# Middle and low part of the mixed rows' split: end of step 5 instead of end of step 3

## The diff under test

In the loop over the steps on VectorE, the call that makes the middle and the low part leaves out the mixed rows in step 3 and is made for them at the end of step 5, in every batch but the last. The operations, their operands and all other engines' programs are the same.

```diff
+MIXED_REST = 5
...
                 for name in jobs_at(b, i, "m"):
                     if name != "codes":
                         take(b, name)
-                finish(b, jobs_at(b, i, "p") + jobs_at(b, i, "m"))
+                finish(b, [name for name in jobs_at(b, i, "p") + jobs_at(b, i, "m") if name != "mixed"])
+                if i == MIXED_REST and b + 1 < B:
+                    finish(b, ["mixed"])
                 if i == 2 and b + 1 < B:
                     split_codes(b)
```

## The computation

```
xn  = layernorm(x)                                  # x: 16 x 512 x 128
out = x + attention(xn) + expert_ffn(xn)

# attention, 16 heads of 8
scores = alpha*tanh(q.k/beta) + lam*(soft_bits.soft_bits)/2 + hexc^T (sum_t w[h,t] M_t) hexc /6*gate
         # soft_bits = tanh(xn@hex_w.T), hexc = tanh(xn@q6_w.T): 6 columns each
attn   = softmax(causal(scores));  attention = (attn @ v) @ out_w.T

# ffn: each token goes to one of 8 experts (argmax of a linear layer)
y = relu(xn@W1[e].T + b1[e]) @ W2[e].T + b2[e]      # 128 -> 512 -> 128
```

## The kernel as it stood

| | before |
|---|---|
| time, median of 3 runs (lowest to highest) | 902.49 us (902.05 to 902.61) |
| profiled execution: time / span | 900.13 us / 898.2 us |
| mean granted TensorE clock | 0.924 |
| TensorE matmul busy | 723.3 us (81%) |
| ScalarE busy | 665.4 us (74%) |
| VectorE busy | 470.6 us (52%) |
| GpSimd busy | 352.8 us (39%) |
| chain that ended last | PE 56%, DVE 20%, ACT 10%, issue 7%, POOL 5%, DMA 1% |

### One profiled run, no edit

One profiled execution on the slowest core, in us unless ns is written; L12 is line 12 of the kernel. 1 busy time (PEld: TensorE's weight loads), 2 busy tenths in 40 slices (PEclk: granted clock), 3 DMA queues, 4 the chain that ended last, 5 costly groups with the idle time before them and its releaser, 6 DMA issues.

```text
span 898.2 us, 17781 instructions
## 1 busy us (share of the span) xinstructions
PE 723.3 (81%) x6278; PEld 393.6 (44%) x6278; DVE 470.6 (52%) x1111; ACT 665.4 (74%) x686; POOL 352.8 (39%) x421
## 2 busy tenths in 40 slices
PE   1454666777898989899898989898989898998666
PEld 0222232333464646455555555464646464543222
DVE  5550588673545555545545464545455555453252
ACT  1122564568887888979797988788878889798993
POOL 3549021122254443526262535353544535231231
PEclk9985676889999999999999999999999999998897
DMA  9795264175676757676766767766766576724482
GB/s 223 160 265 169 89 177 134 68 178 146 192 201 169 176 173 194 174 176 176 189 189 154 211 159 202 183 181 178 206 168 172 175 196 162 185 72 111 97 252 75
DMA packets 108106, 151.67 MB, mean 169 GB/s; under 512 B 13092, under 2 KB 77502, under 8 KB 105918
## 3 DMA queue, kind: packets, MB, share of 16 engines
q1 hardware_dynamic: 91320, 132.98, 56.0%
q0 software_dynamic: 4608, 9.45, 4.2%
q10 hardware_dynamic: 12076, 7.97, 2.9%
HBM read 106.29 MB, written 43.44 MB: 167 GB/s over the span
## 4 chain that ended last, share of the span: by engine, by line
PE 56%; DVE 20%; ACT 10%; issue 7%; POOL 5%; DMA 1%; ACTq 0%; POOLq 0%; DVEq 0%
PE pv L375 17%; PE raw L325 10%; ACT S L619 7%; PE misc L475 5%; PE pv L468 4%; PE pv L400 4%; PE misc L405 3%; DVE rest L737 3%; POOL S L1161 3%; DVE oT L812 3%; PE raw L314 3%; DVE hid L800 3%; ACT raw L607 3%; POOL hid L1161 2%; PE pv L424 2%
## 5 line engine op out<-in xcount | busy, mean ns | idle before, releaser
L619 ACT ACTIVATE S<-raw,par 128x1024 f32<-128x1024 f32 x320 | 355.6, 1111 | 138.6 <-PE raw L325 138.3
L607 ACT ACTIVATE raw<-raw 128x1024 f32<-128x1024 f32 x320 | 325.9, 1019 | 2.3 <-PE raw L314 2.3
L325 PE MATMUL raw<-QS,LK 63*128 63x512 bf16 (+3 forms) x1024 | 203.9, 311 | 35.5 <-ACT S L619 35.2
L314 PE MATMUL raw<-QS,RK 64*128 64x512 bf16 (+3 forms) x1024 | 204.4, 313 | 1.7 <-issue 1.7
L375 PE MATMUL pv<-S,V 128*9 128x512 f32 (+3 forms) x2048 | 179.0, 469 | 19.2 <-DVE hid L800 10.6
L1176 POOL TENSOR_SCALAR_AFFINE_SELECT S<-S 128x512 f32<-128x512 f32 x64 | 42.8, 668 | 355.7 <-ACT S L619 355.5
L325 PEld LDWEIGHTS raw<-QS,LK 63*128 63x128 f16 x1024 | 73.4, 96 | 164.3 <-ACT S L619 104.6
L812 DVE COPY oT<-pv 128x512 f32<-128x512 f32 x64 | 44.2, 691 | 139.3 <-PE pv L375 139.2
L1209 POOL DMA_INDIRECT y_by_token<-rows,idt x72 | 71.3, 990 | 55.5 <-DVE rows L807 40.8
L1200 POOL DMA_INDIRECT rows<-xn_by_token,gidx x72 | 71.2, 989 | 51.1 <-DVE rows L786 32.9
L375 PEld LDWEIGHTS pv<-S,V 128*9 128x9 f32 x2048 | 44.5, 91 | 81.4 <-issue 78.6
(11 more groups left out here) (222 smaller groups left out, 806.7 us busy)
## 6 DMA issues: line engine op xcount, KB each, us to landing
w<-w_transposed_b SPq DMA_DIRECT2D x72, 320.0 KB, 4.0
w<-w_transposed_b SPq DMA_DIRECT2D x72, 258.0 KB, 3.1
QS<-q_parts SPq DMA_DIRECT2D x48, 256.0 KB, 5.3
RK<-k_parts SPq DMA_DIRECT2D x48, 256.0 KB, 4.3
QS<-a_parts SPq DMA_DIRECT2D x16, 480.0 KB, 5.0
QS<-ah_parts SPq DMA_DIRECT2D x16, 480.0 KB, 7.6
q_parts<-partsQ SPq DMA_DIRECT2D x16, 384.0 KB, 2.6
k_parts<-partsK SPq DMA_DIRECT2D x16, 384.0 KB
```

The lines of the kernel that those rows point to most:

```text
L314: m = mm(raw[n % NBUF][:, col:col + T - qs], RK[b % 2][:, h, kt * P:(kt + 1) * P], QS[b % 2][0:RK_ROWS, h, qs:T], start=col // T not in ba ...
L325: yield mm(raw[n % NBUF][:, col:col + T - qs], LK[b % 2][LIN0:ROWS, kt * P:(kt + 1) * P], QS[b % 2][LIN0:ROWS, h, qs:T], start=False, stop ...
L607: nc.scalar.activation(x, x, ACT.Tanh).then_inc(t_done, 1)
L619: nc.scalar.activation(S[:, Q % 2, c, :], raw[n % NBUF][:], ACT.Exp, scale=par[:, 0:1]).then_inc(e_done, 1)
```

## On the chip

Run time went down by 3.3%.

| | before | after |
|---|---|---|
| time, median (lowest to highest), 4 runs each | 902.34 us (902.05 to 902.61) | 870.47 us (867.62 to 872.50) |
| ratio, 95% interval | | 0.9667 (0.9629 to 0.9705) |
| profiled execution: time / span | 900.13 / 898.2 us | 870.13 / 868.1 us |
| mean granted TensorE clock | 0.924 | 0.924 |
| TensorE / ScalarE / VectorE / GpSimd busy | 723.3 / 665.4 / 470.6 / 352.8 us | 710.7 / 664.1 / 459.6 / 352.5 us |

The kernel is faster by 31.9 us, nearly twice the 16.8 us that were forecast, and outside the range. The two spans differ by 30.1 us.

What follows compares the result with a forecast made beforehand. The prediction took a handover through VectorE, not TensorE's matmuls or ScalarE alone, as the bound where the change acts. 12 x 1.4 = 16.8 us off 902.5 us gave 885.7 us, range 882.5 to 891.5 us.

Steps and rivals of the forecast that it cites:

- The wait goes entirely: Steps 3 to 5, expert batches: first hidden copy starts 2.00 us earlier, so TensorE's 1.46 us wait for it vanishes.
- ScalarE follows and little is lost: Just behind that wait: ScalarE, idle 1.13 and 1.03 us there, takes up most of the gain; about 0.05 us off.
- The new place of the two operations costs nothing: On VectorE behind the second hidden copy: the pair's 1.93 us about fills the 1.92 us gap before the merge copy.
- The transfers do not matter: The later store and loads of the mixed rows have more than ten steps until they are needed.
- The sum: Twelve batches with expert work at 1.4 us each give 16.8 us, so 902.5 us becomes 885.7 us.
- The first batches: The two batches with weight preparation may give about 1 us more; lower clock or a new wait may cancel it.

## Looking back

### Why the prediction was right in its direction and wrong in its size

**The main cause.** VectorE made the middle and the low part of the mixed rows (1.24 + 0.69 us) ahead of copying the first expert's hidden layer out of the bank `pv`. TensorE stood 1.46 us for that bank in each of the twelve batches with expert work and 0.88 us again a step later. In every second of these batches its clock fell in the second wait to the lower of its two levels, 1.2 instead of 2.4 GHz, for some 3 us. Moving the two operations behind the copy of the second expert's hidden layer removed the wait and, with it, the fall of the clock. From batch 2's take of the mixed rows to batch 14's the profile shows 572.5 us before and 545.1 us after. Of these 27.4 us, 12 x 1.54 = 18.5 us are the order of work (46.99 to 45.45 us a batch), 8.6 us are what six batches had spent above 46.99 us at the low clock (six extras of 1.2 to 1.6 us), and 0.4 us is the last of the twelve, which is shorter than the others in every one of these kernels (45.09 us after). A further 2.7 us were won ahead of batch 2's take; the last part of this section is about them.

**The wait goes entirely (right).** The prediction said that the first copy of a hidden layer would start 2.00 us earlier and TensorE's wait of 1.46 us would vanish. The waits of TensorE had 16.1 us in 11 times for it and have none after. With only the low part moved, the wait was 0.61 us and the batch 46.13 us.

**ScalarE follows and little is lost (right, a bit small).** ScalarE idled behind this place, so the prediction let it take up all of the wait but 0.05 us, 1.4 us a batch. A batch at full clock became 1.54 us shorter: TensorE came to its next wait, for the copy of the second hidden layer, 1.35 us earlier, and that wait shrank from 0.88 to 0.69 us as well.

**The new place of the two operations costs nothing (right).** VectorE's gap before the copy for the merge, 1.92 us, was said to be just filled by the two operations. After the change 0.93 us of idle time were left there, since the middle part's operation took 0.41 instead of 1.24 us. In its old place it ran beside GpSimd's masking operations (one of 1.10 us at 425.83 beside the 1.24 us at 426.56); in the new one GpSimd was idle. The Trainium skill, page "SBUF — State Buffer", section "Who interferes with whom", says that VectorE's casts in a two-port mode and GpSimd's operations exclude each other on shared ports; the two durations agree with that.

**The transfers do not matter (right).** The store and loads of the mixed rows were said to have time enough when they run later. With both operations in step 3 and only the store released as late as in the changed kernel, the kernel took 0.9994 of the time before (0.9977 to 1.0011).

**The sum (wrong).** The step that failed is the pricing of the wait by its own length alone, 12 x 1.4 = 16.8 us, with the clock entered only as something that might take a little back, where it gave 8.6 us. What came behind the wait was not priced, and there every second batch lost 1.2 to 1.6 us more. That it is the clock was shown with the order of work left as before and repeated matmuls put into TensorE's wait, which left 0.6 us of its 1.46 us: the granted clock stayed at 1.00 in all twelve batches, they lasted 47.0 us each but for the last (46.70 us), and the kernel became faster by the ratio 0.9886 (0.9850 to 0.9921). Read in time, the prediction's own trace had it: two batches in a row lasted 46.99 and 48.4 us, and over 4 us in steps 5 and 6 of the long one the granted clock was 0.74.

The Trainium skill, page "TensorE: Matmul & The Clock Gate", section "What's actually happening", says that the gate sets the clock by how busy the engine has been, with two levels. The repeated matmuls agree with it: the same work in the same order, with TensorE busier, kept the upper level.

**The first batches (about 1 us forecast, 2.7 us seen, not settled).** The take of batch 2 came 2.7 us earlier in the profile after. The stretch between the takes of batches 1 and 2 is the longer, the more of it TensorE spends at its lower clock, one profile each:

| kernel | stretch | of it at the lower clock |
|---|---|---|
| after | 49.85 us | 3.4 us |
| before, with the repeated matmuls | 51.38 us | 6.8 us |
| after, only the low part moved | 52.02 us | 10.2 us |
| before | 52.69 us | 10.2 us |
| after, the two operations at the end of step 4 | 53.39 us | 13.7 us |
| before, only the store released later | 55.92 us | 20.5 us |

The kernel before and the one with only its store released later take the same time in the median, and yet this stretch differs by 3.2 us between their profiles. How much of the 2.7 us belongs to the change is therefore open. Open is also why, before, the clock fell in every second batch and not in each: with only the store released later the same waits of 1.46 us stood in all twelve batches, and the clock fell in five.

### What to carry to other kernels

A wait of TensorE can have two prices: its own length and what the clock loses behind it. Before pricing a wait, set several periods of the loop beside each other; where equal periods differ in length, compare their granted clock stretch by stretch, for the mean over the span hides it (0.924 before and after). When two pieces of work wait on one engine, put the copy that frees a shared bank first and the work that only a distant store needs behind it.

### What was not expected of the hardware

- A wait of 1.46 us followed by one of 0.88 us was enough for TensorE's clock to fall, in six of twelve batches in one profile (1.2 to 1.6 us each) and in five of twelve in the profile with only the store released later. With waits of about 0.6 and 0.9 us it did not fall in any of twelve batches.
- Adding matmuls to TensorE in twelve places, where each took 0.87 us of a wait, made the kernel about 10 us faster.
- One and the same cast of 128 x 512 elements took 1.24 us beside GpSimd's masks and 0.41 us without them.
